# 125-entity tiles with the row term in the mask matmul, a first block in four stretches, and item logits on TensorE

**Profiler page.** How to read it: one execution, slowest core, us unless ns; L and a number is a source line. 1 busy time by engine, 2 the same in 40 slices (tenths; PEclk the granted TensorE clock), 3 DMA queues, 4 the chain that set the end, 5 groups by cost and what they waited for, 6 DMA issues and landing times.

```text
span 1688.3 us, 29882 instructions
## 1 busy us (share of the span) xinstructions
PE 1532.3 (91%) x12636; PEld 577.2 (34%) x12775; DVE 929.9 (55%) x1543; ACT 1168.0 (69%) x1107; POOL 334.5 (20%) x543
## 2 busy tenths in 40 slices
PE   2039999999999999999999999999999999989995
PEld 1012222222222222222222222222222229989995
DVE  7576556675766577567555765766574004223223
ACT  1019898989889898989898989898898980000000
POOL 2522222231223122222222231223120000000000
PEclk7569999999999999999999999999999999999997
DMA  6799898897979797979797888889794315968760
GB/s 176 141 221 212 164 193 162 151 168 157 177 150 189 154 187 151 195 147 188 149 201 147 167 157 163 170 150 190 146 174 122 119 50 182 358 227 276 233 229 19
DMA packets 117015, 291.69 MB, mean 173 GB/s; under 512 B 11088, under 2 KB 11152, under 8 KB 116624
## 3 DMA queue, kind: packets, MB, share of 16 engines
q0 software_dynamic: 73728, 201.36, 63.4%
q1 hardware_dynamic: 40368, 84.07, 14.3%
q10 hardware_dynamic: 2784, 4.29, 0.7%
HBM read 350.34 MB, written 73.47 MB: 251 GB/s over the span
## 4 chain that ended last, share of the span: by engine, by line
PE 69%; issue 20%; DMA 3%; ACT 3%; POOL 2%; ACTq 1%; DVE 1%; POOLq 0%; SPq 0%; DVEq 0%
PE ps L857 29%; PE ps L860 16%; PE ps L829 14%; PE ps L835 9%; DMA edges<-edge 2%; ACTq L704 1%; ACT prob L675 1%; ACT ps L665 1%; POOL off L343 1%; POOL off L348 1%; PE ps L807 1%; PE ps L819 1%; ACT accT L691 1%; DMA rows<-partT 0%; PE ps L890 0%
## 5 line engine op out<-in xcount | busy, mean ns | idle before, releaser
L675 ACT ACTIVATE prob<-ps,t_lo 128x1024 f32<-128x1024 f32 x512 | 568.5, 1110 | 88.6 <-PE ps L835 88.1
L665 ACT ACTIVATE ps<-s_bc,t_hi 128x1024 f32<-128x1024 f32 x512 | 572.7, 1119 | 52.7 <-issue 24.1
L857 PE MATMUL ps<-prob,ent 128*64 128x512 f32 x2048 | 553.2, 618 | 3.4
L860 PE MATMUL ps<-prob,ones 128*32 128x256 f32 x4096 | 327.5, 391 | 0.0
L358 POOL DMA_DIRECT2D edges<-edge x256 | 141.4, 552 | 915.1 <-DVE edge L447 915.1
L452 DVE TENSOR_TENSOR best<-best,off 128x2048 bf16<-128x2048 bf16 x256 | 311.1, 1215 | 0.0
L829 PE MATMUL ps<-off,negbig 128*128 128x512 bf16 x886 | 279.3, 384 | 25.8 <-issue 24.0
L442 DVE TENSOR_SCALAR off<-adjb,code 128x1024 bf16<-128x1024 bf16 x512 | 248.2, 525 | 60.6 <-PE ps L835 57.5
L921 PE MATMUL ps<-adjb,off 128*128 128x129 f16 x4096 | 240.6, 222 | 11.2 <-issue 11.2
L921 PEld LDWEIGHTS ps<-adjb,off 128*128 128x128 fp8e4 x4096 | 238.9, 99 | 11.9 <-issue 11.8
L860 PEld LDWEIGHTS ps<-prob,ones 128*32 128x32 f32 x4096 | 80.6, 108 | 416.3 <-issue 416.3
(11 more groups left out here) (113 smaller groups left out, 409.4 us busy)
## 6 DMA issues: line engine op xcount, KB each, us to landing
adjb<-adj_t POOLq DMA_DIRECT2D x256, 512.0 KB, 12.0
edges<-edge POOLq DMA_DIRECT2D x256, 256.0 KB, 10.0
off<-edges SPq DMA_DIRECT2D x64, 1024.0 KB, 7.0
s_bc<-s_row SPq DMA_DIRECT2D x8, 512.0 KB, 7.9
x_d<-x SPq DMA_DIRECT2D x8, 260.0 KB, 6.9
adjb<-x_d SPq DMA_DIRECT2D x8, 260.0 KB, 4.9
off<-ent_t SPq DMA_DIRECT2D x1, 2048.0 KB, 7.8
off<-x_t SPq DMA_DIRECT2D x1, 2048.0 KB, 12.1
```

Source lines behind the costliest of these rows:

```text
L665: A.activation(score[t % 2], s_bc[:, bass.ds((b % 2) * IB, IB)], ACT.Relu, scale=REST, bias=t_hi[:, bass.ds(jt, 1)]).then_inc(relu_in, 1)
L675: A.activation(prob[:, t % 2, :], score[t % 2], ACT.Exp, bias=t_lo[:, bass.ds(jt, 1)]).then_inc(prob_in, 1)
L857: M(ps[h * F:(h + 1) * F, 4, :], ent[:, jt, :], prob[:, t % 2, h * HALF:(h + 1) * HALF], start=fresh and t == 0, stop=True, skip_group_che ...
L860: ins = M(ps[r * GROUP:(r + 1) * GROUP, 5, 0:QUART], ones[:, 0:GROUP], prob[:, t % 2, r * QUART:(r + 1) * QUART], start=fresh and t == 0, ...
```

**Starting point.**

| | before |
|---|---|
| time, median of 3 | 1688.34 us (1688.12 to 1688.43) |
| the profiled execution's own time | 1690.13 us |
| span of the profile | 1688.3 us |
| PE busy | 1532.3 us (91%) |
| ACT busy | 1168.0 us (69%) |
| DVE busy | 929.9 us (55%) |
| POOL busy | 334.5 us (20%) |
| software DMA queue q0, share of 16 engines | 63.4% |
| mean granted TensorE clock | 0.962 of full |

**Computes.**

```python
# layer 0
Wh = item_embs @ W
We = entity_embs @ W
scores = (Wh @ a1)[:, None] + (We @ a2)[None, :]
e = jnp.where(scores > 0, scores, ALPHA * scores)      # ALPHA = 0.2
e = jnp.where(adj > 0, e, NEG_BIG)
attention = jax.nn.softmax(e, axis=1)
h_prime = attention @ entity_embs + item_embs
x = _layernorm(x + jax.nn.elu(h_prime))
# layer 1
a = (adj == 1).astype(x.dtype)
x1 = a @ x / jnp.sum(a, axis=1, keepdims=True)
x = _layernorm(x + jnp.concatenate([x1, x], axis=1) @ weight + bias)
```

**Change tried.** The entities are laid in 66 tiles of 125 (the last holds 67 entities and padding), so that partitions 125 to 127 of `off` are free; a DMA writes the three parts of the item row there, and `negrow` has ones in those three rows, so that one matmul of 128 rows adds mask and item row. The two row matmuls of each tile fall away. Block 0 is scored in four units of 5, 7, 9 and 12 pairs, each later block in two of 17 and 16. The rows go from `partT` to `rowst` and from there, repeated for each tile of the unit, into the ring of 24 pairs of `off`. The item logits are matmuls of a transposed x, 16 wide ones for the row and 64 thin ones for the column, in place of the reduction on GpSimd. The sums of a tile are multiplied one tile later than before, with four `prob` buffers in place of two. The Relu reads a row scaled beforehand. x for layer 1 is stored by item and read in tiles of 125.

```diff
+J = 125
+JT = 66
+JLAST = N - (JT - 1) * J
...
-RING = 6
...
+RING = 24
 SLOTS = 6
+ESLOTS = 4
+LEAD = 21
+PROBS = 4
+GROUP = 3
+GROUPS = BP // GROUP
...
+UNITS = [(0, k0, k1) for k0, k1 in ((0, 5), (5, 12), (12, 21), (21, BP))]
+UNITS += [(b, k0, k1) for b in range(1, BLOCKS) for k0, k1 in ((0, 17), (17, BP))]
...
+        def slot(q):
+            return (q % RING) * PW
+
+        def slot_runs(u):
+            q0, n = first_pair(u), pairs_of(u)
+            head = min(n, RING - q0 % RING)
+            return [(q0, head)] + ([(q0 + head, n - head)] if head < n else [])
+
+        def rows_due(u):
+            return 16 * sum(len(slot_runs(v)) for v in range(u + 1))
...
+            def place_rows(u):
+                sp.wait_ge(partT_in, u + 1)
+                if u:
+                    sp.wait_ge(rows_ld, rows_due(u - 1))
+                sp.dma_start(rowst[J:P, :].rearrange("k (t p) -> k t p", p=P), partT[:, :]).then_inc(rowst_ld, 16)
+                sp.wait_ge(rowst_ld, 16 * (u + 1))
+                for q, n in slot_runs(u):
+                    sp.dma_start(off[J:P, slot(q):slot(q) + n * PW].rearrange("k (t i) -> k t i", i=IB),
+                                 rowst[J:P, :].unsqueeze(1).to_broadcast([3, n * PAIR, IB])).then_inc(rows_ld, 16)
...
+            sp.wait_ge(sline_in, BLOCKS)
+            sp.dma_start(s_row, s_line).then_inc(srow_out, 16)
+            for u in range(U):
+                place_rows(u)
...
+                sp.dma_start(x16_d[b * IB:(b + 1) * IB].rearrange("(t p) w -> p t w", p=P), x16[:, :, :])\
+                  .then_inc(x16_st, 16)
...
-            pool.wait_ge(ld_x, 16)
-            pool.wait_ge(wa_in, 1)
-            pool.tensor_tensor(x_all, x_all, wa[:, 0, :].unsqueeze(1).to_broadcast([P, TILES, F]), ALU.mult)\
-                .then_inc(s_step, 1)
-            width, steps = F // 2, 1
-            while width > 1:
-                pool.wait_ge(s_step, steps)
-                pool.tensor_tensor(x_all[:, :, 0:width], x_all[:, :, 0:width], x_all[:, :, width:2 * width],
-                                   ALU.add).then_inc(s_step, 1)
-                width, steps = width // 2, steps + 1
-            pool.wait_ge(s_step, steps)
-            pool.tensor_tensor(s_col[:, :], x_all[:, :, 0:1].rearrange("p t o -> p (t o)"),
-                               x_all[:, :, 1:2].rearrange("p t o -> p (t o)"), ALU.add).then_inc(s_in, 1)
...
+            V.memset(negrow[:], 1.0).then_inc(prep, 1)
...
+            link(V.memset(negrow[:, J:P], 0.0), prep, 1)
+            link(V.tensor_scalar(negrow[0:J, 0:J], ident[0:J, 0:J], -BIG, None, ALU.mult), prep, 1)
...
+                if u == 0:
+                    dve.wait_ge(scol_ps, 1)
+                    V.tensor_copy(s_col[:], ps[:, 7, HALF - TILES:HALF]).then_inc(mean_step, 1)
...
+            for u in range(U):
+                q0, n = first_pair(u), pairs_of(u)
+                b = UNITS[u][0]
+                for k in range(n):
+                    if q0 + k == 16:
+                        dve.wait_ge(srow_out, 16)
+                    sweep(q0 + k)
+                    relus_behind(q0 + k)
...
+                    if u >= 2 and k == n - 3:
+                        evac(u - 2)
+                        if closes(u - 2):
+                            weigh(b - 1)
+                stats(u)
...
-            def relu(b, c, oo, t):
-
-                act.wait_ge(prob_in, (b * OPB + (c * OPU + oo)) * OCT + (t + 1))
-                jt = (c * OPU + oo) * OCT + t
-                A.activation(score[t % 2], s_bc[:, bass.ds((b % 2) * IB, IB)], ACT.Relu, scale=REST,
-                             bias=t_hi[:, bass.ds(jt, 1)]).then_inc(relu_in, 1)
...
+            def relu(g):
+
+                if by_vector(g):
+                    return
+                b, jt = divmod(g, JT)
+                if b >= 2 and jt == 0:
+                    act.wait_ge(sbc_ld, 16 * (b - 1))
+                if g >= 2:
+                    act.wait_ge(prob_in, g - 1)
+                A.activation(score[g % 2][0:J], s_bc[0:J, b % 2, :], ACT.Relu,
+                             bias=t_hi[0:J, jt:jt + 1]).then_inc(relu_in, 1)
+
+            def exp(g):
+
+                act.wait_ge(score_in, g + 1)
+                if g >= PROBS:
+                    act.wait_ge(sums_in, g - PROBS + 1)
+                jt = g % JT
+                A.activation(prob[0:J, g % PROBS, :], score[g % 2][0:J], ACT.Exp,
+                             bias=t_lo[0:J, jt:jt + 1]).then_inc(prob_in, 1)
+
+            def take_sums(u):
+
+                act.wait_ge(sums_in, last_tile(u))
+                if u:
+                    act.wait_ge(acc_T, u)
                 A.copy(accT[:, :], ps[:, 4, :])
                 A.copy(denT[:, :], ps[:, 5, 0:QUART]).then_inc(acc_in, 1)
 
-            def take_parts(u, c):
+            def take_parts(u):
+
                 act.wait_ge(parts_T, u + 1)
-                if not (isinstance(u, int) and u == 0):
-
-                    act.wait_ge(rows_ld, u * 32)
-                A.copy(partT[:, :], turn16).then_inc(partT_in, 1)
-
-
-                act.wait_ge(partT_in, u + 1)
-                for h in range(2):
-                    act.dma_start(rows[h * GROUP:h * GROUP + 3, c, :].rearrange("k (t p) -> k t p", p=P),
-                                  partT[h * 3 * HT:(h + 1) * 3 * HT, :]).then_inc(rows_ld, 16)
-
-            def exp_decay(b):
-                act.wait_ge(shift_in, b + 1)
-                A.activation(decay[:], shift[:], ACT.Exp).then_inc(decay_in, 1)
+                if u:
+                    act.wait_ge(rowst_ld, 16 * u)
+                A.copy(partT[:, :], turn_p).then_inc(partT_in, 1)
+
...
+            for b in range(BLOCKS):
+                if b >= 2:
+                    pe.wait_ge(sline_in, b - 1)
                 for h in range(2):
-                    for q in range(HALF // P):
-                        at = h * HALF + q * P
-                        ins = M(score[n][:, at:at + P], ident16[:, :], negbig[:, :], start=q == 0, stop=True,
-                                skip_group_check=True)
-
-            pe.wait_ge(wa_in, 1)
-            pe.wait_ge(s_in, 1)
-            nc.tensor.transpose(ps[0:TILES, 6, 0:P], s_col[:, :], ident[:, :]).then_inc(pe_prep, 1)
+                    at = b * IB + h * HALF
+                    ins = M(score[b % 2][:, h * HALF:(h + 1) * HALF], wac[:, :], x_turned[:, at:at + HALF],
+                            start=True, stop=True)
+                ins.then_inc(sline_ps, 1)
+
+            pe.wait_ge(ld_ent, 16)
+            SEVEN = 7
+            whole_sevens = (JT - 1) // SEVEN
+            for n in range(whole_sevens):
+                M(ps[:, 7, 0:SEVEN * F], ones[0:J, :], ent[0:J, n * SEVEN:(n + 1) * SEVEN, :]
+                  .rearrange("p t f -> p (t f)"), start=n == 0, stop=True, skip_group_check=True)
+            for t in range(whole_sevens * SEVEN, JT):
+                rows = J if t < JT - 1 else JLAST
+                M(ps[:, 7, 0:F], ones[0:rows, :], ent[0:rows, t, :], start=False, stop=True, skip_group_check=True)
+            for t in range(TILES):
+                ins = M(ps[:, 7, HALF - TILES + t:HALF - TILES + t + 1], x_turned[:, t * P:(t + 1) * P], wac[:, 0:1],
+                        start=t == 0, stop=True, skip_group_check=True)
+            ins.then_inc(scol_ps, 1)
...
-            def add(b, c, oo, t):
-
-                o = b * OPB + (c * OPU + oo)
...
+            def add(g):
+
+                q = g // PAIR
+                if by_vector(g):
+                    pe.wait_ge(vrelu_in, vector_relus(g))
+                else:
+                    pe.wait_ge(relu_in, scalar_relus(g))
+                at = slot(q) + g % PAIR * IB
                 for h in range(2):
-                    M(score[t % 2][:, h * HALF:(h + 1) * HALF], negbig[:, :],
-                      off[:, bass.ds((o % RING) * (OCT * IB) + t * IB + h * HALF, HALF)],
-                      start=False, stop=True, skip_group_check=True)
+                    ins = M(score[g % 2][:, h * HALF:(h + 1) * HALF], negrow[:, :],
+                            off[:, at + h * HALF:at + (h + 1) * HALF], start=False, stop=True, skip_group_check=True)
+                ins.then_inc(score_in, 1)
+
+            def gather(g, fresh):
+
+                pe.wait_ge(prob_in, g + 1)
+                jt = g % JT
+                pr = prob[0:J, g % PROBS, :]
                 for h in range(2):
-
-                    g = h * GROUP
-                    ins = M(score[t % 2][:, h * HALF:(h + 1) * HALF], onesr[g:g + 3, :],
-                            rows[g:g + 3, c, :], start=False, stop=True,
-                            skip_group_check=True)
-                ins.then_inc(score_in, 1)
-
...
-                    M(ps[h * F:(h + 1) * F, 4, :], ent[:, jt, :], prob[:, t % 2, h * HALF:(h + 1) * HALF],
...
+                    M(ps[h * F:(h + 1) * F, 4, :], ent[0:J, jt, :], pr[:, h * HALF:(h + 1) * HALF],
+                      start=fresh, stop=True, skip_group_check=True)
```

(203 more changed lines are left out.)

542 lines of the change are left out of this document (219 added, 323 removed).

**Predicted.** ScalarE was to bound the layer-0 loop, ending near 77 + 1214 + 29 + 12 = 1332 us, 60 earlier; with layer 1's additions, 1688 - 60 + 12 = 1640, given as 1644 us for small boundary waits, range 1620 to 1682.

**After the run.** Change in run time: +23.4%.

| | before | after |
|---|---|---|
| time, median | 1688.38 us | 2083.47 us |
| ratio to before | | 1.234 (95% interval 1.231 to 1.237) |
| the profiled execution's own time, its span | 1690.13, 1688.3 us | 2081.87, 2080.0 us |
| PE busy | 1532.3 us (91%) | 1583.9 us (76%) |
| ACT busy | 1168.0 us (69%) | 1182.7 us (57%) |

A forecast was written before the change was run, and what follows sets the result against it.

The forecast's parts named there:

- TensorE sets the pace; without the row matmuls ScalarE does, at 2.30 us a tile.: Layer-0 tile loop: TensorE drops from 2.43 to about 2.00 us, ACT becomes the limit; 528 x 2.30 = 1214 us.
- gaps between ScalarE's operations: Layer-0 tile loop: two ACT gaps of 0.03 to 0.04 us a tile, added to 2.24 us of work.
- Layer 1 grows by 1/32, 7.5 us, and some 5 us for smaller pieces.: Layer 1: 4224 instead of 4096 matmuls add 7.5 us; smaller pieces of x store and load add some 5.
- 29 us at the boundaries: Loop, 17 unit boundaries: ACT also copies sums and parts, some 29 us together, an estimate.
- and 12 us of waits in block 0.: Loop, block 0: transfers, still about 3.7 us a pair, cost another 12 us of waits.
- The loop starts at 75 to 80 us.: Loop start: 75 to 80 us instead of 117.9; five pairs suffice, after thin item-logit matmuls and entity sums on TensorE.
- The strongest way to the other side: Loop: two row transfers in a row, worse-spread 125-row transfers; 3 to 4 us a boundary, 0.2 a tile, about 1700; slower 0.09.
- 1640: Whole kernel: the sum 1688 - 60 + 12, stated as 1644 us for small waits at the boundaries.

**Why the prediction was wrong.**

The prediction was 1644 us (1620 to 1682) with 0.88 for faster; measured were 2083.5 us. The main cause is two transfers that the change reshaped, and that the prediction had priced at almost nothing. In layer 1 the edge loads of 125 rows keep only a third of the DMA engines busy, and the stage behind the loop grew by 234 us; at the start of each unit of the loop, TensorE waits for the item rows, 253 us in 18 waits. Together they are more than the loss of 395 us, since the tile did become cheaper, by 93 us over the loop. The steps one by one:

- "TensorE sets the pace; without the row matmuls ScalarE does, at 2.30 us a tile." The mechanism was right, the size somewhat off: the tile takes 2.18 us. The sum added gaps between ScalarE's operations which, once nothing holds it up, overlap instead: start to start they are 1.13 and 1.05 us. That was 61 us better than forecast. The row matmuls were taken for 0.43 us of TensorE's time; start to start they had taken 0.32 us in the kernel before, and TensorE went from 2.43 to 2.11 us.
- "Layer 1 grows by 1/32, 7.5 us, and some 5 us for smaller pieces." This step failed. It scaled the matmuls and never asked whether the loads would still keep ahead of them. The DMA share fell from 0.64 to 0.34 and the rate from 217 to 127 GB/s, and a block takes 68 us. TensorE waited 165 us for edges, and its layer-1 matmuls took 246 instead of 222 ns at a granted clock of 0.84 instead of 0.94, 73 us more with the added ones. With the 125-row load issued as 112 and 13 rows, same bytes and same places, the queue moved 7405 instead of 3739 packets in 60 us, and the kernel took 1873.5 us instead of 2083.5, with the matmuls at 222 ns again: this is shown. The Trainium skill, DMA: Bandwidth & Descriptors, in Why a DMA increments its semaphore by 16 and not by 1, under How many engines (k), says that a transfer is split over the largest number of engines up to 16 that divides the outer sizes of its source and its destination. For 125 that rule gives 5, and for 112 and 13 it gives 16 and 13. The trace agrees: the edge loads' queue took 32.5% of 16 engines, 5.2 of them. After that mend the stage takes 322 us, still 25 more than before, with the queue at 100% in the 60 us looked at; the matmuls are busy 10.5 us more, 7.5 of them by the count, and idle 20 us more before them. What they idle for was not taken apart.
- "29 us at the boundaries", for ScalarE's copies, "and 12 us of waits in block 0." This failed too: the wait for the rows was no term of the sum. The rows have to be in the ring before the first tile of a unit, and they now come in two transfers that wait for each other, 7.4 and 14.9 us under load, where the first is issued when about 10 us of scored work are left (22.3 us less a wait of 12.5). The old rows came in two small transfers side by side, and TensorE waited 0.4 us in all for them. Sending the first two pairs ahead alone cut the waits from 253 to 108 us and the time to 1942.8 us; taking the row term out of the mask matmul, so that two small transfers side by side are enough, cut them to 32 us and the time to 2000.5 us, although TensorE then works 0.32 us a tile more. So as it was built the fold of the rows cost 83 us net; with the first two pairs ahead it is 58 us better than the row term outside (1942.8 against 2000.5). No run issued the first transfer earlier. That the copy is slow because it uses few engines was my theory; it fell: as transfers of one row each it kept a DMA share of 0.8 to 1.06 instead of 0.18, and yet needed 13.1 us instead of 11.3 us from the first issue where no adjacency was loaded, and the kernel took 2062.7 us. What holds the copy stays open.
- "The loop starts at 75 to 80 us." It started at 116.3 us. x landed at 40 us, behind the entities, whose 125 rows landed at 30 us; then the logits took 27.6 us in 32 wide matmul records, the entity sums 9 us and the thin matmuls 23 us, in a row on TensorE. The prediction gave all of this no row of its own. With the entities in 112 and 13 rows x was there at 25 us and the loop began at 103 us.
- The strongest way to the other side was named rightly, two transfers in a row and 125-row transfers that spread worse, but priced at 3 to 4 us a boundary and about 1700 us, with a chance of 0.09. The waits were 14 us each on average, and the poor spread was put on the loop's tiles, where GpSimd's transfers of 125 rows kept a DMA share of 0.82 over the loop, as before, instead of on SyncE's loads in layer 1.

Taken as sums from the trace: 1640 + 39 (start) - 61 (tile) + 241 (rows, less the 12 forecast) + 222 (layer 1 and what is behind the loop) - 3 (the rest of the boundaries, 26 us instead of 29, the slow matmuls behind each wait among them) = 2078 us, beside a span of 2080. With the edge loads and the entities both issued as 112 and 13 rows, and the first two pairs of rows sent ahead, the kernel took 1705.2 us, 1.0% above before. Its loop starts 15 us earlier than before and takes 11 us more, since the faster tile and what is left of the waits for rows, 108 us, nearly cancel; the stage behind it takes 18 us more. So even with these mends the change gained nothing here.

**What to carry to other kernels.**

When a change alters the outer size of tiles, look at every transfer that has this size, not only at the arithmetic: 125 rows on the SyncE queue moved at about 130 GB/s what 112 + 13 rows moved at about 250. Where a small transfer moves onto the start of each stage, compare its latency under load with the work that is left when it is issued; 22 us against 10 us cost more here than a matmul saved in each tile. A low DMA share beside an engine that waits for DMA is a sign of transfers that do not spread, or that wait for one another.

**What the runs showed of the hardware.**

- Two bf16 matmuls of 3 rows and 512 columns took 0.32 us together when their operands lay on partitions 0 to 2 and 32 to 34, and 0.53 us when both lay on partitions 0 to 2. One of them lasts 0.38 to 0.39 us in both kernels, so the two run at the same time in the first case and only in part in the second.
- A transfer of 12 packets of 2 KB in the middle of the adjacency stream took 5.7 to 7.3 us, and the 6 KB of the rows 7.4 us, against 2.0 us when no adjacency was loaded.
- Behind a wait of 12.5 us TensorE's next matmuls took about twice their time (two mask matmuls 1.04 us instead of 0.54, four entity matmuls 1.91 instead of 1.01) at a granted clock of 0.50, the level of 1.2 GHz, and the next tile was at full speed again. Behind a wait of 4.05 us it was the same (1.03 and 1.90 us). Over the loop the mean granted clock was 0.91, where it had been 1.00.
